# Graph attention with layer norm: the halves of a mask tile summed by a reduction over pairs instead of an addition of two operands

**Profiler page.** How to read it: one execution, slowest core, us unless ns; L and a number is a source line. 1 busy time by engine, 2 the same in 40 slices (tenths; PEclk the granted TensorE clock), 3 DMA queues, 4 the chain that set the end, 5 groups by cost and what they waited for, 6 DMA issues and landing times.

```text
span 156.5 us, 2365 instructions
## 1 busy us (share of the span) xinstructions
PE 143.9 (92%) x796; PEld 108.4 (69%) x796; DVE 107.2 (69%) x278; ACT 89.4 (57%) x119; POOL 91.2 (58%) x95
## 2 busy tenths in 40 slices
PE   7599999959999999999999999999989999998930
PEld 2388888837787777878777788777766874585610
DVE  0686975744299892982987762765666993779892
ACT  3543222024897648998789513999847338555200
POOL 4677888787787877787777777777710400002010
PEclk9999999996999999999999999999999999999997
DMA  4999999794699993144550694760134941622113
GB/s 131 399 361 377 380 396 390 277 349 189 239 411 394 301 374 105 65 159 185 198 201 2 191 344 174 209 231 5 68 135 147 136 187 71 257 78 80 61 67 138
DMA packets 14526, 33.09 MB, mean 212 GB/s; under 512 B 3888, under 2 KB 4016, under 8 KB 12976
## 3 DMA queue, kind: packets, MB, share of 16 engines
q1 hardware_dynamic: 7136, 23.68, 42.2%
q10 hardware_dynamic: 4528, 8.15, 14.2%
q0 software_dynamic: 2848, 1.10, 3.2%
HBM read 24.51 MB, written 8.40 MB: 210 GB/s over the span
## 4 chain that ended last, share of the span: by engine, by line
POOL 54%; issue 17%; PE 14%; DVE 8%; DMA 5%; ACT 0%; DVEq 0%
POOL adjv L356 54%; PE main L1208 4%; PE main L1209 3%; DMA adjv<-adj,idx 3%; PE e L1273 2%; PE e L1282 2%; DMA ed_in<-edges 2%; DVE mx L792 1%; PE e L1301 1%; PE e L1287 1%; DVE late L943 0%; DVE xs L955 0%; DVE xs L938 0%; DVE xsub L928 0%; DVE fstats L945 0%
## 5 line engine op out<-in xcount | busy, mean ns | idle before, releaser
L356 POOL DMA_INDIRECT adjv<-adj,idx x79 | 85.6, 1083 | 25.9 <-issue 23.8
L1208 PE MATMUL main<-xh,m 128*128 128x512 f32 x192 | 79.2, 412 | 0.0
L1209 PE MATMUL main<-xl,m 128*128 128x512 f32 x192 | 75.1, 391 | 0.0
L1208 PEld LDWEIGHTS main<-xh,m 128*128 128x128 f32 x192 | 36.0, 188 | 7.4 <-issue 0.7
L1209 PEld LDWEIGHTS main<-xl,m 128*128 128x128 f32 x192 | 36.1, 188 | 7.2 <-issue 0.7
L429 ACT ACTIVATE xh<-xs 128x512 fp32r<-128x512 f32 (+1 forms) x11 | 9.1, 827 | 20.1 <-DMA xs<-x 20.1
L1311 PE MATMUL main<-xh,m 128*128 128x512 f32 x64 | 17.0, 402 | 3.6 <-ACT xh L429 1.8
L466 ACT ACTIVATE a<-a,minus 128x2048 f32<-128x2048 f32 x9 | 18.0, 1998 | 0.9 <-ACT stage L444 0.9
L468 ACT ACTIVATE m<-a,ones_f 128x2048 fp32r<-128x2048 f32 x9 | 18.1, 2008 | 0.3
L440 ACT ACTIVATE stage<-main 128x512 f32<-128x512 f32 x15 | 8.8, 592 | 16.6 <-PE main L1209 8.3
L1315 PE MATMUL main<-xl,m 128*128 128x512 f32 x64 | 17.4, 410 | 0.0
(11 more groups left out here) (168 smaller groups left out, 123.5 us busy)
## 6 DMA issues: line engine op xcount, KB each, us to landing
a<-adj_blocks SPq DMA_DIRECT2D x12, 1024.0 KB, 7.6
out<-xs SPq DMA_DIRECT2D x16, 256.0 KB, 2.4
prod_rows<-stage ACTq DMA_DIRECT2D x15, 257.0 KB, 3.5
xs<-x ACTq DMA_DIRECT2D x5, 512.0 KB, 10.2
a<-adj_first SPq DMA_DIRECT2D x5, 512.0 KB, 7.7
xs<-x ACTq DMA_DIRECT2D x6, 256.0 KB, 5.5
a<-adj_first SPq DMA_DIRECT2D x6, 256.0 KB, 5.4
adjv<-adj,idx POOLq DMA_INDIRECT x79, 3.3
```

Source lines behind the costliest of these rows:

```text
L356: g.indirect_dma_start(adjv[:, c:c + 1], None, flat, bass.IndirectOffsetOnAxis(idx[:, c:c + 1].bitcast(u32), 0)).then_inc(adj_lot[lot], 16)
L1208: mm(main[:, t % 4, :], mask, xh[:, k, :], start=(k == 0), stop=False)
L1209: last = mm(main[:, t % 4, :], mask, xl[:, k, :], start=False, stop=(k == T - 1))
```

**Old kernel.**

| what | value |
|---|---|
| median of 3 runs (lowest to highest) | 158.05 us (157.82 to 159.96) |
| profiled execution, its own time | 158.62 us |
| span of the profiled execution | 156.5 us |
| TensorE matmuls (PE), busy | 143.9 us (92%) |
| VectorE (DVE), busy | 107.2 us (69%) |
| GpSimd (POOL), busy | 91.2 us (58%) |
| ScalarE (ACT), busy | 89.4 us (57%) |
| the 79 gathers of GpSimd (line 356), mean of one | 1083 ns |

**Task.**

```python
sub, obj = rel_pair_index[:, 0], rel_pair_index[:, 1]
q = (x[sub] @ Wq.T + bq).reshape(-1, HEADS, DK)
k = (x[obj] @ Wk.T + bk).reshape(-1, HEADS, DK)
att = ((q * k).sum(-1) / np.sqrt(DK)).T
scores = zeros((HEADS, n, n)).at[:, sub, obj].set(att)
scores = where((1.0 - adj).astype(bool)[None], -inf, scores)
scores = scores.at[:, di, di].set(1e-07)
attn = softmax(scores, axis=2)
x = layernorm(x + (attn.sum(axis=0) / HEADS) @ x)
```

**Modification.** In `halves(t)`, which VectorE runs once for each of the tiles 4 to 15, the addition of the columns 0 to 1023 and 1024 to 2047 of a mask becomes one `tensor_reduce` along the innermost axis of a view of the same mask, in which each pair (n, n + 1024) lies along that axis. The output, its type, its place in the order and the waits are the same. The sums of the first four tiles (line 659) stay additions.

```diff
                 src = mask_of(t).bitcast(f32)
-                v.tensor_tensor(cs[:, t % 2, :], src[:, 0:N // 2], src[:, N // 2:N], ALU.add).then_inc(sem.halves, 1)
+                pairs = src.rearrange("p (b n) -> p n b", b=2)
+                with nc.allow_low_precision("sums of two masks are 0, 1 or 2"):
+                    v.tensor_reduce(cs[:, t % 2, :], pairs, AX.X, ALU.add).then_inc(sem.halves, 1)
```

**Outcome.** Run time went up by 1.4%.

The changed kernel took 160.14 us (median; 159.31 to 161.25), beside 157.94 us for the kernel before in the same comparison: ratio 1.0145, 95% interval 1.0099 to 1.0192, so 1.6 to 3.0 us slower. The profiled execution took 160.25 us, its span is 158.1 us (156.5 before).

A forecast was written before the change was run, and what follows sets the result against it. It took TensorE to bound the kernel from 43 to 116 us. Stalls of 2.2 + 0.7 = 2.9 us, plus 0.5 on top, made 158.05 + 3.4, about 161.5 us; range 159.2 to 165.5 eight times in ten.

The forecast's parts named there:

- priced by the elements it reads: Each VectorE reduction of halves in tiles 4 to 15 reads 2048 elements: 2.29 us estimated, against 1.22 for the addition.
- The 0.15 us that it took as fixed: In the estimate for one VectorE reduction, some 0.15 of the 1.22 us is fixed, giving 1.22 + 1.07 = 2.29 us.
- VectorE's gaps would be used up by tile 10: Seven halves (tiles 4 to 10) before `y_row` of tile 4 add 7.5 us, against gaps of 3.6 us in all.
- TensorE would stall for 2.2 us before tile 8: TensorE wants the bank of `y_row` of tile 4 at 71.83: 2.2 us stall, part perhaps earlier, at tile 7's count.
- `y_row` of tile 4 at 3.9 us later: On VectorE, `y_row` of tile 4 ends at 74.05 instead of 70.14 us, 3.9 us later.
- the halves of tiles 14 and 15 would delay the last lot by 0.7 us: Ahead of the last lot's scan, 2.14 us more meet a gap of 1.47; slots and all that follows come 0.7 later.
- the 0.5 us set on top: Added to the 2.9 us sum: 0.5 us for a longer reduction over pairs or a lower clock after the stall.
- The likelier side that the prediction named: Whole kernel slower by over 2%: chance 0.53, against 0.43 for within 2% and 0.04 for faster by over 2%.
- The rival, that the reduction would free GpSimd: Reduction as long as the addition, GpSimd's gathers (average 1.08 us) not held up, about 157.4 us; no separate chance given.

**Why the prediction was right, and where it missed.**

The main cause: a reduction over 2048 elements costs VectorE 2.36 us where the addition of two halves cost 1.22, and at three places of its fixed order TensorE waits for what stands behind it. The places are the count of tile 7 (0.62 us), the first product of tile 8, which needs the bank that `y_row` of tile 4 frees (1.63), and the total of the last lot of edges (1.34, where the kernel before waited for 0.66). In the two traces that is 3.6 us against 0.7: 2.9 us more. The time rose from 157.94 to 160.14 us.

- That the reduction would be priced by the elements it reads was right: 2.29 us were estimated from a reduction of 1024 elements that took 1.22 us, and 2.36 were measured. The 0.15 us that it took as fixed fits too: a reduction of 512 elements in the kernel before took 0.69. The Trainium skill's page "VectorE: DVE Perf Modes", section "The perf-mode tier table", lists the reduction with its slowest mode alone, for every operand in the table; the trace agrees, with 2363 ns for 2048 elements and 1220 for 1024.
- That VectorE's gaps would be used up by tile 10 and TensorE would stall for 2.2 us before tile 8, part of it at the count of tile 7, was right: 0.62 + 1.63 = 2.25 us. It put `y_row` of tile 4 at 3.9 us later; counted from the first halves, VectorE ended it 4.1 us later. With all twelve reductions and `y_row` of tile 4 moved ahead of the halves of tile 10, the stall at tile 8 went from 1.6 us to none (the kernel took 159.41 us).
- That the halves of tiles 14 and 15 would delay the last lot by 0.7 us was right in size: the wait went from 0.66 to 1.34 us. With the reduction in these two tiles alone it was 1.3 us as well (the kernel took 158.96 us).
- The term that was mis-sized is the 0.5 us set on top "for a longer reduction over pairs or a lower clock after the stall". No row carried it. The reduction was 0.07 us longer than estimated, but the stalls came out as summed without the 0.5. TensorE's granted clock was 1.00 from 45 to 120 us in both traces, and what the span holds behind the first count of a tile, without those waits, grew by 0.3 us in that pair of traces. Without that term the sum gives 161.0 us; 160.14 were measured, and the difference to before of 1.6 to 3.0 us holds the 2.9 of the stalls, near its upper end. The likelier side that the prediction named, slower by over 2%, did not come: it was 1.45%.
- What made the middle of the measured difference, 2.3 us, smaller than 2.9 is only partly shown. In the traced pair the spans differ by 1.6 us, because the changed kernel reached its first count of a tile 1.6 us sooner. The change does not touch that stage: in the trace of the kernel before TensorE's granted clock was 0.50 from 35 to 38 us, and 1.00 in the changed one. That is a difference between two executions, and its size in this pair is chance. A kernel with additions can lose such a start again, as it then waits for GpSimd's gathers: the kernel before waited for the last lot's total for 0.7 us with the first count at 38.86 and for 0.9 with it at 38.49, and with additions and five gathers left out it waited 0.8 us for the lot ahead of the last with the first count at 37.12. How often this happens in executions without a trace stays open. With the reduction in tiles 4 to 10 alone the traced stalls were 2.3 us, and yet the time was level with before (158.85 us, ratio 0.999), which the stalls alone do not explain.
- The rival, that the reduction would free GpSimd, was half right: the freeing came (the last gather issued 2.8 us sooner, mean 1049 ns instead of 1083), the equal length of reduction and addition did not. That the freeing is worth something without the stalls is likely: with nine reductions placed where TensorE does not wait and `y_row` of tile 4 moved, the kernel took 155.89 us, ratio to before 0.982 (0.974 to 0.991), while the moved `y_row` with additions gave 0.998 (0.992 to 1.003). How much of that gain is the gathers' was not settled: leaving out 5 of the 79 gathers, with additions, took 157.25 us, ratio 0.996 (0.990 to 1.002), and its traced span was 0.9 us above that with nine reductions, 0.8 of it a wait for gathers.

**What to carry to other kernels.**

Price an instruction by the elements that it reads per stream: a sum of two halves as an addition reads two streams side by side, as a reduction one stream of twice the length. Then don't multiply the price by the count; walk along the engine's fixed order, take off the gaps, and ask at each place where another engine waits how late it now is: all twelve longer instructions cost 2.9 us of waits here, and nine of them cost none once the other three were kept as additions and one `y_row` was moved ahead of the halves of tile 10. A change with a visible cost can hide a gain on an engine that nobody looked at, so read the slow engine's neighbours too.

**What the runs showed of the hardware.**

- An addition of VectorE with both operands in SBUF holds up GpSimd's indirect DMA: a gather that started 0.13 us into an addition of 1.22 us took 1.92 us instead of 0.94, while 18 of 19 gathers that started inside reductions took 0.94 each. The Trainium skill's page "SBUF — State Buffer", section "Who interferes with whom", states that an instruction with two SBUF inputs contends with a GpSimd instruction that reads SBUF and that a reduction does not contend on this chip; the trace agrees with both. The page also tells of a probe in which a `tensor_tensor` did not stall DMA; here one held up these gathers by up to 0.98 us, and the measurement decides.
- With one of its two operands in PSUM an instruction of VectorE did not hold up the gathers: in the kernel before, all ten that started inside the comparisons of line 743, which take the slot numbers from PSUM, took 0.94 to 0.95 us. One of them, with the comparisons ahead of it (VectorE first, then GpSimd):

```profile
52.67 2.89 DVE L743 TENSOR_TENSOR folds<-e,distinct 128x1280 bf16<-128x1280 f32 x2
```

```profile
54.05 0.94 POOL L356 DMA_INDIRECT adjv<-adj,idx  x1 [0.30 <-issue]
```

- One operand in SBUF was not always safe: in the changed kernel a gather that started at 50.44, inside VectorE's mask instruction of line 669 (49.98 to 51.19), took 1.55 us.
- Pairs 4 KB apart cost little against elements in a row: 2.36 us for a sum of 2048 elements, where 2.29 is an estimate from a maximum over 1024 in a row (1.22) and a sum of 512 (0.69). No reduction of 2048 elements in a row was run beside it.
